# One gathered tile of 32 as single-row copies, products a block ahead, and one-hots in one instruction, in a two-layer graph network

**Profiler page.** How to read it: one execution, slowest core, us unless ns; L and a number is a source line. 1 busy time by engine, 2 the same in 40 slices (tenths; PEclk the granted TensorE clock), 3 DMA queues, 4 the chain that set the end, 5 groups by cost and what they waited for, 6 DMA issues and landing times.

```text
span 4019.5 us, 59570 instructions
## 1 busy us (share of the span) xinstructions
PE 2862.9 (71%) x15146; PEld 2384.5 (59%) x15147; DVE 1529.4 (38%) x6281; ACT 729.7 (18%) x1357; POOL 2998.7 (75%) x3227
## 2 busy tenths in 40 slices
PE   4656565666555655666578888887888888888787
PEld 3434443444444444444368877777777877888777
DVE  4333333333333333333443343333333333343333
ACT  3111111111111111111331111121112112211211
POOL 7777777777777777777567777777777777777776
PEclk9777767776777677777656667777777677666776
DMA  3222222222222222222232222222222222222221
GB/s 76 54 55 56 55 54 55 56 55 54 55 57 54 55 54 57 54 56 54 74 83 53 50 50 54 50 50 52 51 51 50 52 52 50 50 52 52 52 52 41
DMA packets 178094, 219.83 MB, mean 55 GB/s; under 512 B 61707, under 2 KB 127508, under 8 KB 178076
## 3 DMA queue, kind: packets, MB, share of 16 engines
q0 software_dynamic: 100352, 154.34, 19.1%
q1 hardware_dynamic: 77724, 65.27, 5.7%
HBM read 209.77 MB, written 9.60 MB: 55 GB/s over the span
## 4 chain that ended last, share of the span: by engine, by line
POOL 70%; issue 25%; PE 1%; DVE 1%; DMA 1%; POOLq 1%; ACT 1%; DVEq 0%; ACTq 0%; SPq 0%
POOL g L500 70%; DMA g<-in_x_dram,idx 1%; PE bank L609 1%; ACT shared L794 0%; POOLq L498 0%; POOLq L493 0%; PE bank L701 0%; POOLq L496 0%; DVE g L977 0%; ACT g L771 0%; DMA g<-x_rows,idx 0%; DMA shared<-in_src_dram 0%; DVE lnmv L1039 0%; ACT shared_f L807 0%; DVE reach L841 0%
## 5 line engine op out<-in xcount | busy, mean ns | idle before, releaser
L500 POOL DMA_INDIRECT g<-x_rows,idx x1568 | 1482.4, 945 | 480.8 <-issue 478.9
L500 POOL DMA_INDIRECT g<-in_x_dram,idx x1568 | 1482.1, 945 | 478.7 <-issue 475.6
L609 PE MATMUL bank<-onehot,g 128*96 128x96 f32 x6272 | 985.3, 324 | 1077.8 <-ACT g L771 766.2
L609 PEld LDWEIGHTS bank<-onehot,g 128*96 128x96 f32 x6272 | 867.9, 228 | 1245.3 <-ACT g L771 863.3
L977 DVE TENSOR_TENSOR g<-bank,g 128x384 f32<-128x384 f32 x784 | 432.0, 553 | 1342.9 <-DMA g<-in_x_dram,idx 621.1
L952 DVE TENSOR_SCALAR onehot<-iota_row,rel 128x96 f32<-128x96 f32 x3136 | 624.1, 291 | 14.1
L598 PE MATMUL bank<-V_s,hT 97*128 97x96 f32 x3136 | 549.1, 349 | 7.7
L590 PE MATMUL bank<-eaT,V_pad 68*96 68x128 f32 x3136 | 549.6, 350 | 0.5 <-ACT eaT L726 0.5
L598 PEld LDWEIGHTS bank<-V_s,hT 97*128 97x128 f32 x3136 | 530.6, 263 | 28.1 <-issue 27.9
L581 PE MATMUL bank<-We_diag,eaT 128*128 128x384 f32 x784 | 520.0, 762 | 0.0
L590 PEld LDWEIGHTS bank<-eaT,V_pad 68*96 68x96 f32 x3136 | 518.6, 226 | 1.1 <-ACT eaT L726 1.0
(11 more groups left out here) (95 smaller groups left out, 850.2 us busy)
## 6 DMA issues: line engine op xcount, KB each, us to landing
g<-in_x_dram,idx POOLq DMA_INDIRECT x1568
ea<-in_edge_attr_dram SPq DMA_DIRECT2D x196, 128.0 KB
g<-x_rows,idx POOLq DMA_INDIRECT x1568
ea<-in_edge_attr_dram SPq DMA_DIRECT2D x196, 68.0 KB
shared<-in_x_dram SPq DMA_DIRECT2D x25, 187.5 KB
ck_rows<-in_x_dram SPq DMA_DIRECT2D x25, 168.0 KB
x_rows<-shared_f SPq DMA_DIRECT2D x25, 168.0 KB
ck_rows<-x_rows SPq DMA_DIRECT2D x25, 168.0 KB
```

The lines of the kernel that those rows point to most:

```text
L500: nc.gpsimd.indirect_dma_start(out=g[:, u, j * D:(j + 1) * D], out_offset=None, in_=table[:, :], in_offset=bass.IndirectOffsetOnAxis(ap=id ...
L609: last = nc.tensor.matmul(ps_agg[0:D, 0:WINDOW], g[:, u, j * D:(j + 1) * D], of[:, j, :], start=(j == 0), stop=(j == TILES - 1))
```

**Starting point.**

- time, median of 3: 4024.45 us
- span of the profiled execution: 4019.5 us (its own time is one of the three, 4024.42 to 4024.64)
- busy: PE, PEld, DVE, ACT, POOL: 2862.9, 2384.5, 1529.4, 729.7, 2998.7 us
- chain that ended last: POOL 70%, issue 25%, all others 5%
- DMA traffic: 219.83 MB, mean 55 GB/s

**Computes.**

```python
# layer 0
msg = relu(x[src] + edge_attr_32 @ We + be)
h = relu((x + segment_sum(msg, dst)) @ W1 + b1) @ W2 + b2
x = layernorm(x + relu(batchnorm(h) * gamma + beta))
# layer 1
w = relu(edge_attr_17 @ V1.T + c1) @ V2.T + c2
agg = segment_sum(w * x[src], dst)
x = layernorm(x + relu(x @ Ws.T + bs + agg @ Wn.T + bn))
```

**Patch.** The last tile of the third block of every round (one of 32) is no longer fetched by GpSimd. SyncE issues 72 and ScalarE 56 copies of one row of 384 bytes each into a tile of its own, `gx`, from addresses that they load into registers from a table; the next round's copies wait until VectorE has used the tile. TensorE makes the products of block b+1 before the aggregate of block b (in layer 1 the hidden units of block b+2 as well), and VectorE joins block b before it adds the window of block b-1. The one-hot of a block is one tensor_tensor with the column numbers in PSUM. SyncE no longer waits for a stored chunk at once but in a later turn. The diff, cut:

```diff
...
     SHARED = (BLOCKS * BLOCK - E) // TILES
+    ROW_U = RING // 2
+    ROW_J = TILES - 1
+    ROW_BYTES = D * 4
+    SP_PARTS = (16, 20, 20, 16)
+    ACT_PARTS = (20, 20, 16)
...
 
         aggA = sb("aggA", [D, N + WINDOW])
-        aggB = sb("aggB", [D, N + WINDOW])
+        spare = sb("spare", [P, N + WINDOW])
...
-        onehot = sb("onehot", [P, TILES, WINDOW])
+        onehot = sb("onehot", [P, 2, TILES, WINDOW])
+        gx = sb("gx", [P, D])
+        gx_bytes = gx[:, :].bitcast(u8)
+        row_src = sb("row_src", [P, 2, P], i32)
         onehot_far = sb("onehot_far", [P, TILES, WINDOW])
...
+        class SingleRows:
+            def __init__(self, eng, name, first, parts, landed, waited):
+                self.eng, self.name, self.first, self.parts, self.landed, self.waited = eng, name, first, parts, landed, waited
+                self.issued = 0
+            def issue(self, table, layer, r, part):
+                if part == 0 and not (isinstance(r, int) and layer * ROUNDS + r == 0):
+                    self.eng.wait_ge(gx_free, r + layer * ROUNDS)
+                    self.eng.sem_inc(self.waited, 1)
+                before, count = self.first + sum(self.parts[:part]), self.parts[part]
+                self.issued += 1
+                at = [self.eng.alloc_register(f"{self.name}_row{self.issued}_{n}") for n in range(count)]
+                self.eng.load(at, row_tbl[0:1, ds(r * P + before, count)])
+                for k in range(count):
+                    self.eng.dma_start(gx_bytes[before + k:before + k + 1, :], table[:, ds(self.eng.snap(at[k], True, min_val=0, max_val=(N - 1) * ROW_BYTES), ROW_BYTES)]
+                                       ).then_inc(self.landed[part], 16)
...
                 def store(c):
                     sp.wait_ge(ck_yn_ready, c + 1)
                     store_chunk(out, c, ck_yn, ck_stored)
-                    sp.wait_ge(ck_stored, c * 32 + 32)
+                    sp.reg_add(stores, stores, 1)
+                def release():
+                    sp.wait_ge(ck_stored, sp.snap(stores, min_val=1, max_val=CHUNKS) * 32)
                     sp.sem_inc(ck_yn_free, 1)
-                    sp.reg_add(stores, stores, 1)
+                    sp.reg_add(released, released, 1)
 
...
+                            if u < RING - 1:
+                                single.issue(table_bytes, layer, t - 1, u + 1)
+                            if layer and u == 2:
+                                release_if_stored()
                     if layer == 0 and isinstance(t, int) and t == 0:
                         sp.wait_ge(meta_set, 3)
+                        sp.wait_ge(row_tbl_in, 32)
                     rounds.load(t, META_DUE)
                     sp.reg_mov(loaded, rounds.chunk)
                     with sp.If(rounds.due() >= rounds.next_chunk() + 1):
                         load(rounds.due_chunk())
                         rounds.chunk_done()
-                    if layer:
-                        store_if_behind()
+                    single.issue(table_bytes, layer, t, 0)
...
                             nc.gpsimd.indirect_dma_start(
                                 out=g[:, u, j * D:(j + 1) * D], out_offset=None, in_=table[:, :],
...
+                        return
+                    s = t * RING + (v + layer * BLOCKS)
+                    if n == ahead + 1:
+                        turn_edges(v % RING, s, t + (layer * ROUNDS + v // RING), F)
+                    else:
+                        stages[ahead - n](t * RING + v, v % RING, s)
+                for v in range(ahead + 1):
+                    for n in range(1, ahead + 2):
+                        if v - ahead - 1 + n >= 0:
+                            stage_of(0, v - ahead - 1, n)
 
                 def one_round(t):
                     rounds.load(t)
                     for u in range(RING):
-                        final = isinstance(t, int)
                         s = t * RING + (u + layer * BLOCKS)
+                        for n in range(1, ahead + 2):
+                            stage_of(t, u, n)
                         aggregate(u, s, *rounds.reach(u), messages_ready)
-                        if not (final and u == RING - 1):
-                            features(t * RING + (u + 1), (u + 1) % RING, s + 1)
-                        if not (final and u >= RING - 2):
-                            turn_edges((u + 2) % RING, s + 2, t + (layer * ROUNDS + (u + 2) // RING), F)
 
                         if u < 3:
                             with pe.If(rounds.due() >= rounds.next_chunk() + 1):
...
+            edges(0, F0, (features0,), lambda s, h: pe.wait_ge(msg_ready, s * 2 + (RING + h + 1)))
...
 
...
+                        if not (final and v >= RING):
+                            turned(t * RING + v, v % RING, t * RING + (v + layer * BLOCKS))
+                        v = u + ahead - 1
+                        if not (final and v >= RING):
+                            post(t * RING + v, v % RING, t * RING + (v + layer * BLOCKS))
+                        if u == ROW_U and not final:
+                            single.issue(table, layer, t + 1, 0)
+                        if u == ROW_U + 1 and not final:
+                            single.issue(table, layer, t + 1, 1)
+                        if first and u < 2:
+                            for part in ((0,), (1, 2))[u]:
+                                single.issue(table, layer, 0, part)
+                        if not first and u == 0:
+                            single.issue(table, layer, t, 2)
+                one_round(0)
+                with act.Fori(1, ROUNDS - 1) as t:
+                    one_round(t)
...
+                def join(t, u, s):
+                    for h in range(2):
+                        half = g[:, u, h * HALF * D:(h + 1) * HALF * D]
+                        tiles = HALF - (u == ROW_U and h == 1)
+                        dve.wait_ge(feat_made, s * 2 + (RING + h + 1))
+                        dve.wait_ge(rows_in[u][h], t * (16 * tiles) + (layer * ROUNDS + 1) * (16 * tiles))
+                        if tiles < HALF:
+                            most = tiles * D
+                            for landed, parts in ((gx_in_sp, SP_PARTS), (gx_in_act, ACT_PARTS)):
+                                for n, count in enumerate(parts):
+                                    dve.wait_ge(landed[n], t * (16 * count) + (layer * ROUNDS + 1) * (16 * count))
+                            nc.vector.tensor_tensor(half[:, most:], ps_feat[h][:, most:HALF * D], gx[:, :], op).then_inc(gx_free, 1)
+                            nc.vector.tensor_tensor(half[:, 0:most], ps_feat[h][:, 0:most], half[:, 0:most], op).then_inc(joined, 1)
+                        else:
+                            nc.vector.tensor_tensor(half, ps_feat[h][:, 0:HALF * D], half, op).then_inc(joined, 1)
...
                         s = t * RING + (u + layer * BLOCKS)
-                        lo, hi = rounds.reach(u)
-                        nc.vector.tensor_copy(rel[:, :], rel_all[:, ds(b * TILES, TILES)]).then_inc(rel_set, 1)
-                        nc.vector.tensor_copy(rel_far[:, :], rel_all[:, ds(b * TILES, TILES)]).then_inc(rel_set, 1)
-                        dve.wait_ge(rel_set, s * 2 + (RING + 2))
-                        build_onehot(onehot, rel).then_inc(onehot_ready, 1)
-                        if u in early:
+                        before = not (first and u == 0)
+                        if before:
+                            nc.vector.tensor_copy(rel_far[:, :], rel_of(b - 1)).then_inc(rel_set, 1)
+                        nc.vector.tensor_tensor(onehot[:, u % 2], ps_iota.unsqueeze(1).to_broadcast([P, TILES, WINDOW]),
+                                                rel_of(b).unsqueeze(2).to_broadcast([P, TILES, WINDOW]),
+                                                ALU.is_equal).then_inc(onehot_ready, 1)
+                        join(t, u, s)
+                        nc.vector.tensor_copy(idx[:, u, :], src_all[:, ds((b + RING) * TILES, TILES)]).then_inc(idx_ready, 1)
+                        if before:
+                            if u == 0:
+                                lo, hi = (dve.snap(r, min_val=0, max_val=N - 1) for r in (last_lo, last_hi))
...
```

More of the change, by code:

```diff
@@ L49, in gnn_two_layers_kernel @@
     i32 = mybir.dt.int32
+    u8 = mybir.dt.uint8
     u32 = mybir.dt.uint32
@@ L71, in gnn_two_layers_kernel @@
     SHARED = (BLOCKS * BLOCK - E) // TILES
+    ROW_U = RING // 2
[3 more added lines that the diff above has]
+    ACT_PARTS = (20, 20, 16)
+    SP_ROWS, ACT_ROWS = sum(SP_PARTS), sum(ACT_PARTS)
+    assert SP_ROWS + ACT_ROWS == P
     EPS = 1e-5
@@ L147, in gnn_two_layers_kernel @@
         aggA = sb("aggA", [D, N + WINDOW])
-        aggB = sb("aggB", [D, N + WINDOW])
+        spare = sb("spare", [P, N + WINDOW])
+        aggB = spare[0:D, :]
+        row_tbl = spare[D:D + 1, 0:ROUNDS * P].bitcast(i32)
         idx = sb("idx", [P, RING, TILES], i32)
```

(129 more changed lines are left out.)

33 lines of the change are left out of this document (17 added, 16 removed).

**Outcome.** Run time went down by 3.0%.

The kernel after takes 3905.29 us (median of 4 runs, 3902.39 to 3905.45), before 4024.43 us: ratio 0.9702, 95% interval 0.9688 to 0.9716, 119.1 us less. The profiled execution is the 3902.39 us one, with a span of 3900.2 us.

The account below looks back on a forecast made before the run. GpSimd's gathers, 1568 a layer at 1.25 us each, were taken to bound both layers; 98 fewer save 122.5 us, so 4024.5 - 122.5 = 3902 us, range 3890 to 3970 with 8 chances in 10.

Parts of the forecast that it names:

- the number of gathers: GpSimd, both layers: 49 gathers fewer in each layer, 98 x 1.25 = 122.5 us saved.
- The other parts: Shorter one-hots, later store waits, products ahead of the aggregate: remove nothing the end waits for, only give other engines slack.
- the slack: Other engines need it: TensorE is busy 1415 of 1700 us in layer 1, 86% once the round falls to 38.75 us.
- a smaller loss: ScalarE's bursts of copies may delay its activations and so the aggregates; no size given; slower in all 0.16.
- The price of a copy: 0.36 to 0.45 us each: SyncE's 72 take 26 to 32 us, ScalarE's 56 20 to 25, within 38.75 us.
- The strongest way to the other side: A copy costs 0.56 us, SyncE needs 41.8 us a round and sets the pace: about 4200 us; slower in all 0.16.

**Why the prediction was right.**

Predicted were 3902 us (3890 to 3970) and faster; measured 3905.29 us.

**The main cause is the number of gathers.** The prediction took the time as 3136 gathers of 1.25 us in a row on GpSimd and the gain as 98 x 1.25 = 122.5 us. With those 98 gathers left out of the kernel before and nothing put in their place, it took 3900.0 us beside 4022.2 us on the same chip: 122.2 us. With the copies taken out of the kernel after and all 3136 gathers back, it took 4019.7 us, the time of before (ratio 0.9994, interval 0.9984 to 1.0003). The change saves 119.1 us because GpSimd, which sets the pace in both kernels, has 98 gathers fewer at 1.25 us each.

**The other parts save nothing of themselves: right, as far as it can be measured.** The same 4019.7 us beside 4022.2 us shows it for the order ahead (TensorE makes a block's products before the aggregate of the block before, with ScalarE's and VectorE's work in step), the one-hot in one instruction and the later stores together.

**Why the slack is needed: a wrong reason.** The prediction said that the other engines need the slack because TensorE's share would rise to 86% as the round falls to 38.75 us. The old order had no trouble at that round: in the kernel before with 98 gathers left out TensorE's share did rise, to 84% of the middle of layer 1 (1351.75 of 1600 us), and still GpSimd waited only 8.2 us for it. After the change TensorE was busy 81% of that stretch, at a mean granted clock of 0.75 of full speed, where it was 0.71 before.

**What the order ahead is for: weighed far too lightly.** The prediction had ScalarE's bursts of copies delaying its activations as "a smaller loss". With the same copies in the old order the kernel took 5045.9 us, 25% more than before, and GpSimd waited 1133.6 us for aggregates. A burst (1.4 us of address loading and up to 20 copies in 6.4 us) stood ahead of the copy of the next block's edge features, on which TensorE's products wait. With ScalarE's 56 copies a round left out of that kernel it took 3899.7 us in one run, so the loss came with them alone. Making products a block ahead puts this wait off the path: it brings no gain, but without it, or another way to keep the bursts off the path, the gain of 119 us is a loss of 1024 (5045.9 beside 4022.2 us). That the forecast of the time held although this was weighed wrongly is luck: the change brought the order ahead along, and the prediction's reason for it was another. The experiment changed TensorE's, ScalarE's and VectorE's order and the one-hot at once; the one-hot weighs little at least with the order ahead, as the kernel after took 3909.9 us in one run with the eight instructions put back, while the old order with the new one-hot was not tried. Which of the three engines' orders suffices was not tried, nor another placing of the bursts.

**The price of a copy: a little high, and an address load missing, and the two about cancel.** Estimated were 0.36 to 0.45 us for a copy and 26 to 32 us a round for SyncE's 72, with 6 us or more to spare. A copy took 0.32 us (0.228 on the queue, a register move of 0.029 and gaps), but each part first loads its addresses for 1.3 us, which the sum had left out: 72 x 0.32 + 4 x 1.3 + 4 x 0.36 = 29.7 us. ScalarE's copies are 22.2 us with their address loads, where 20 to 25 were estimated. That the sums came out near is luck, as two errors met. The queues fit, but more tightly than forecast: SyncE's queue also loads and stores chunks and does register work between the parts, which the sum left out too, and it waited only 3.5 us a round (347.2 us in all) for the tile to come free. In 14 of 98 rounds VectorE waited for copies, 114.3 us in all, and GpSimd, with 4.0 us of waiting for TensorE in the whole run, hardly felt it.

**The strongest way to the other side** was that SyncE's work exceeds the round and sets the pace. Its price did not occur, its mechanism is real: with all 128 copies on SyncE the kernel took 5722.9 us, in rounds of 54.8 and 58.8 us, and SyncE's queue made up 76% of the chain. The Trainium skill says on "DMA: Bandwidth & Descriptors", section "Issuing engines are not separate DMA queues", that DMAs started from several engines share the same 16 DMA engines, so that spreading them saves only the issuing engine's time, "usually small relative to the DMA itself". For this kernel's copies of 384 bytes the issuing time had more weight: moving 56 copies a round from ScalarE to SyncE cost 1818 us, in one run.

**The last 3 us.** The kernel after saved 119.1 us where leaving the gathers out saved 122.2. By one trace of each, the span of the kernel after is 3.3 us longer than that of the kernel before with the gathers left out (3900.2 and 3896.9 us), and the pieces lie in three places. Before the gather at 68 us GpSimd stood idle for 2.6 us, in place of 0.3. From the last gather of layer 0 to the first of layer 1 it took 77.6 us in place of 75.7, and from the start of the last gather to the end 22.1 in place of 20.3. Elsewhere the gathers of the kernel after came a little more evenly and gave about 2.7 us back. Of the first piece the trace shows what stood before it: VectorE had waited 15.2 us, until 61.7 us, for the first rounds' copies, which begin only when the table of addresses is ready (the first at 27.3 us on SyncE and 36.9 us on ScalarE). That this wait causes the late gather was not tried by itself, and the cause of the other two pieces is open.

**What to carry to other kernels.**

Where one engine issues an even row of operations and sets the end, moving one of them to idle queues was worth close to its pitch here (119.1 us for 98 of 1.25 us), as the queues hold a round of the substitutes: count copies, address loads, register work and transfers that already stand there. A queue that also computes has a second limit beside its total: every burst delays the next instruction that others wait for. Here the work that depends on it was put a block ahead; smaller bursts or other places for them were not tried. Test such a preparation together with what it prepares, since alone it shows 0.06% here, and missing it costs 25%.

**What was not expected of the hardware.**

A copy of one row of 384 bytes with a register address held SyncE's queue 0.228 us and ScalarE's 0.214 us at the median, less than the 0.36 us that the store of a chunk of results held it in the kernel before. Loading registers from SBUF grew with their number: 1.13 to 1.47 us for 16 to 20 registers on SyncE, 2.02 to 2.14 us for 32. The shortest loads are those of one register, once a round in the kernel before (duration ns min/median/max):

```profile
L313 SPq TENSOR_LOAD <-meta x98: 266/438/472, 26.0 to 3948.6; - x98
L313 ACTq TENSOR_LOAD <-meta x98: 276/280/493, 26.3 to 3962.5; - x98
```

The Trainium skill has a floor of about 600 ns for `tensor_load` ("DMA: Bandwidth & Descriptors", section "Latency and other measured facts"). This case's traces differ: all 98 loads of one register on each of these two queues took less, 0.27 to 0.49 us. Some 12,500 copies more left GpSimd's gathers at 944 ns.
